# A fused cross-attention and routed-FFN kernel: the next group's q projected half a step earlier into a second buffer, routing positions one step later, two buffers of scaled rows, 71 expert tiles

### Which function is being tuned?

```python
def attention(query, key, value, mask, ...):        # H = 16 heads, DK = 16, 77 keys
    q, k, v = _proj(query, Wq, bq), _proj(key, Wk, bk), _proj(value, Wv, bv)
    scores = einsum('bhqd,bhkd->bhqk', q, k) / sqrt(DK)
    p = softmax(where(mask == 0, -1e9, scores))
    return einsum('bsd,ed->bse', merge_heads(p @ v), Wo) + bo

def ffn(x, ...):                                    # E = 8 experts, top K = 2
    scores = softmax(xt @ gate_w.T)
    top_vals, idx = top_k(scores, 2)
    xs = xt[:, None, :] * weights[:, :, None]
    for e in range(E):
        h  = silu(xs @ w1[e].T + b1[e])
        x2 = h @ w2[e].T + b2[e]
        x3 = xs @ w3[e].T + b3[e]
        y  = y + sum(x2 * x3 * (idx == e), axis=1)
    z = silu(xt @ sw1.T) * (xt @ sw2.T) @ sw3.T
    return y + z

x = x + attention(layernorm(x), ctx, ctx, mask, ...)
x = x + ffn(layernorm(x), ...)
```

### What was edited?

The q projection of group s + 1 is done in the middle of step s, into the one of two q buffers that the step does not read; the two layernorm transposes, the gate and the routing change their places in the lists of all engines accordingly. The statistics of the first layernorm (ln1) are taken two groups ahead. The ranks and positions of a group's routing come one step later. The rows scaled for the scatter have two buffers. The bias is added to the residual at the start of the next step. The number of expert tiles NT is 71 in place of 72. Buffers used only for the setup share their memory with the second q buffer.

```diff
-NT = (2 * TOK) // P + E
+NT = (2 * TOK) // P + E - 1
-        qT = sb1("qT", [P, 2, DC, GT], F32R)
+        qT_even = sb1("qT_even", [P, 2, DC, GT], F32R)
+        qT = (qT_even, qT_odd)
-        scaled = sb1("scaled", [P, 2 * TT, XW])
+        scaled = sb1("scaled", [P, 2, 2 * TT, XW])
...
# GpSimd
             def step(s, ffn, att, front):
-                if ffn:
-                    g = s - 1
-                    scale_shift(g, mv2, ve2, ng2, rs2, nm2, ln2_mv, ln2_ve, ln2_rs, ln2_nm, xn2_ok)
-                if front:
-                    scale_shift(s + 1, mv1, ve1, ng1, rs1, nm1, ln1_mv, ln1_ve, ln1_rs, ln1_nm, xn_ok)
-                if ffn and not (isinstance(g, int) and g == 0):
-                    scatter(g - 1)
-                if att:
-
-                    xr_in.wait(pool, s)
...
+                if ffn:
+                    add_bias(s - 1)
+                    scale_shift(s - 1, mv2, ve2, ng2, rs2, nm2, ln2_mv, ln2_ve, ln2_rs, ln2_nm, xn2_ok)
+                if s >= 2:
+                    scatter(s - 2)
+                if s + 2 < NG:
+                    scale_shift(s + 2, mv1, ve1, ng1, rs1, nm1, ln1_mv, ln1_ve, ln1_rs, ln1_nm, xn_ok)
...
# ScalarE
                 if tiles[0] == 0:
                     w_ok.wait(act, g)
-                    scat.wait(act, g - 1)
+                    scat.wait(act, g - 2)
...
                     probT_tile(s, 0, (1, 2))
+                if front:
+                    xnT_done.wait(act, s)
+                    normalise(s + 1, xa, rs1, nm1, ln1_nm, xn, xn_ok)
...
                     exp_tile(s, 1)
                     if behind:
                         scale_rows(s - 2, (2,))
+                    if front:
+                        q_done.wait(act, s)
+                        high(s + 1, xnT, GB, xnT_done, xnT_hi)
                     probT_tile(s, 1, (0,))
...
                     normalise(s - 1, x1, rs2, nm2, ln2_nm, xn2, xn2_ok)
+                if front:
...
+                    for c in range(DC):
+                        q_done.wait(act, s + 1, c)
+                        nc.scalar.activation(qT[(s + 1) % 2][:, HI, c, :], GB[c][:, :], ACT.Identity,
+                                             bias=bq_sb[:, c:c + 1]).then_inc(q_hi.sem, 1)
                 if att:
                     exp_tile(s, 2)
+                    probT_tile(s, 2)
...
# VectorE
                 if att:
                     norm(s, 0)
                     softmax(s, 2)
...
-                elif front:
-                    ln1(s + 1)
-                if att:
-                    norm(s, 1)
-                if ffn:
-                    low(s - 1, x2T, GB, x2T_hi, x2T_lo)
...
-                if att:
-                    softmax(s, 3)
-                if ffn:
-                    route_top(s - 1)
...
                 if front:
                     low(s + 1, xnT, GB, xnT_hi, xnT_lo)
...
                 if att:
-                    norm(s, 2)
-                if ffn:
-                    route_weights(s - 1)
-                    route_pos(s - 1, RKB)
...
+                    norm(s, 1)
+                if s >= 2:
+                    route_pos(s - 2, RKB)
                 if front:
                     for c in range(DC):
                         q_hi.wait(dve, s + 1, c)
...
                 if att:
+                    softmax(s, 3)
...
+                    norm(s, 2)
+                if ffn:
+                    low(s - 1, x2T, GB, x2T_hi, x2T_lo)
...
+                if s + 2 < NG:
+                    ln1(s + 2)
+                if ffn:
+                    route_top(s - 1)
+                    route_weights(s - 1)
...
                     norm(s, 3)
...
# TensorE
                     probs_V(s, 0)
-                    probs_T(s, 1, (0, 1, 2))
+                if front:
+                    xn_ok.wait(pe, s + 1)
+                    if ffn:
+                        x1_ok.wait(pe, g)
...
+                    transpose4(xn, GB, xnT_done)
+                if att:
+                    probs_T(s, 1, (0, 1))
+                    if s >= 2:
+                        pt_ev.wait(pe, s, 3 * 1 + 0)
+                        ranks(s - 2, RKB)
+                    probs_T(s, 1, (2,))
+                if front:
+                    xnT_lo.wait(pe, s + 1)
...
+                    q_half(s + 1, 0)
+                if att:
                     probs_V(s, 1)
+                if front:
+                    q_half(s + 1, 1)
...
+                if att:
+                    scores(s, 3)
+                    probs_T(s, 2, (0, 1))
+                if front and att:
+                    q_lo.wait(pe, s + 1)
                 if ffn:
                     xn2_T(g)
...
                 if att:
-                    scores(s, 3)
-                if att:
-                    probs_T(s, 2, (0, 1))
+                    probs_T(s, 2, (2,))
+                    probs_V(s, 2)
                 if ffn:
                     gate_logits(g)
...
-                if front:
-                    xn_ok.wait(pe, s + 1)
-                    if ffn:
-                        lgs_ok.wait(pe, g)
...
-                    transpose4(xn, GB, xnT_done)
-                if att:
-                    probs_T(s, 2, (2,))
-                    probs_V(s, 2)
-                    probs_T(s, 3, (0, 1))
...
-                    q_half(0)
-                if att:
-                    if ffn:
-                        pt_ev.wait(pe, s, 3 * 3 + 2 - 2)
-                        ranks(g, RKB)
-                    probs_T(s, 3, (2,))
-                if front:
-                    q_half(1)
...
+                if att:
+                    probs_T(s, 3, (0, 1, 2))
                     probs_V(s, 3)
```

More of the change, by code:

```diff
@@ L124, in xattn_ffn_kernel, with sb0 @@
         gate_f = sb1("gate_f", [P, DC, GW])
-        wk_sb = sb1("wk_sb", [P, DC, D])
-        wv_sb = sb1("wv_sb", [P, DC, D])
-        ctx_sb = sb1("ctx_sb", [P, DC, B, SK])
+        with ExitStack() as setup:
+            def sb0(name, shape, dt=F32):
+                return sb(name, shape, dt, setup)
+            wq_raw = sb0("wq_raw", [P, DC, D])
+            wk_sb = sb0("wk_sb", [P, DC, D])
+            wv_sb = sb0("wv_sb", [P, DC, D])
+            ctx_sb = sb0("ctx_sb", [P, DC, B, SK])
+            mask_i = sb0("mask_i", [P, B, SK], I32)
+            maskr_i = sb0("maskr_i", [P, B], I32)
+            valid = sb0("valid", [P, B, SK])
+            inval = sb0("inval", [P, B, SK])
+            validr = sb0("validr", [P, B])
+            cnt = sb0("cnt", [P, B])
+            noany = sb0("noany", [P, B])
+            cnt1 = sb0("cnt1", [P, B])
+            rcnt = sb0("rcnt", [P, B])
+            ksum = sb0("ksum", [P, DC, B])
+            kmean = sb0("kmean", [P, DC, B])
+            kraw = sb0("kraw", [P, DC, B, SK])
+            kval = sb0("kval", [P, DC, B, SK])
+            kfill = sb0("kfill", [P, DC, B, SK])
+            kT = sb0("kT", [P, DC, B, SK])
+        qT_odd = sb1("qT_odd", [P, 2, DC, GT], F32R)
+        sb1("setup_rest", [P, 7 * GT])
         wq_sb = sb1("wq_sb", [P, 2, DC, D], F32R)
@@ L176, in xattn_ffn_kernel @@
         attn = sb1("attn", [P, TT, D])
+        with ExitStack() as table:
+            past = sb("past", [P, NT, E], F32, table)
+            pastn = sb("pastn", [P, NT, E], F32, table)
         attnT = sb1("attnT", [P, 2, DC, GT], F32R)
@@ L343, in steps @@
         def steps(body):
-            body(-1, False, False, True)
-            body(0, False, True, True)
-            body(1, True, True, True)
+            for s in range(-1, NG):
+                body(s, s > 0, s >= 0, s + 1 < NG)
         def split_at(g, i):
@@ L422, in step @@
             def step(s, ffn, att, front):
+                if s + 2 < NG:
+                    xn_ok.wait(sp, s + 1)
+                    load_x(s + 2)
                 if ffn:
@@ L431, in step @@
                                  ).then_inc(x2t_out.sem, 16)
-                if front and not (isinstance(s, int) and s + 2 >= NG):
-                    xn_ok.wait(sp, s + 1)
-                    load_x(s + 2)
             steps(step)
[L438 to L441, removed]
             def load_raw(k):
@@ L523, in _ @@
             store_xz(NB - 1)
-            with sp.Fori(1, NT // NX - 1) as i:
-                for j in range(NX):
-                    next_xs(i, j)
+            for t in range(NX, NT - NX):
+                next_xs(t // NX, t % NX)
             for j in range(NX):
-                y_out[j].wait(sp, NT // NX - 1)
+                y_out[j].wait(sp, (NT - 1 - j) // NX)
             xz_out.wait(sp, NB - 1)
@@ new lines, in add_bias @@
+            def add_bias(g):
+                xr_in.wait(pool, g)
+                if g == 0:
+                    pool.wait_ge(s_bias, 16 * 4)
+                nc.gpsimd.tensor_tensor(xr[:, :, :], xr[:, :, :], bo_sb[:, :].unsqueeze(1).broadcast_to([P, TT, D]),
+                                        ALU.add).then_inc(xr_ok.sem, 1)
+            def step(s, ffn, att, front):
+                if s == -1:
```

(74 more changed lines are left out.)

84 lines of the change are left out of this document (23 added, 61 removed).

### Where does the old version spend its time?

How to read it: one execution, slowest core, us unless ns; L and a number is a source line. 1 busy time by engine, 2 the same in 40 slices (tenths; PEclk the granted TensorE clock), 3 DMA queues, 4 the chain that set the end, 5 groups by cost and what they waited for, 6 DMA issues and landing times.

```text
span 678.4 us, 13789 instructions
## 1 busy us (share of the span) xinstructions
PE 609.7 (90%) x4016; PEld 540.5 (80%) x4016; DVE 505.4 (75%) x1185; ACT 310.3 (46%) x634; POOL 228.4 (34%) x339
## 2 busy tenths in 40 slices
PE   5699989998999889898849989899999999999995
PEld 3598988887888888797838878788888788878884
DVE  4975878787887888877527767788888788866665
ACT  2144557574664738475643443343434334332231
POOL 3028202616070514352516501444444444430000
PEclk9899999999998989998978989999999999999999
DMA  8001222424242404146756865433333333328984
GB/s 255 29 2 32 71 85 64 157 64 157 63 157 63 141 17 149 41 148 225 273 225 217 309 220 181 142 102 110 96 110 98 95 109 94 109 91 286 318 288 150
DMA packets 58984, 94.00 MB, mean 139 GB/s; under 512 B 5801, under 2 KB 48169, under 8 KB 56617
## 3 DMA queue, kind: packets, MB, share of 16 engines
q1 hardware_dynamic: 50928, 72.68, 33.1%
q0 software_dynamic: 7184, 20.10, 8.1%
q10 hardware_dynamic: 808, 0.42, 0.3%
HBM read 54.22 MB, written 38.96 MB: 137 GB/s over the span
## 4 chain that ended last, share of the span: by engine, by line
PE 44%; DVE 17%; DMA 14%; issue 10%; ACT 8%; POOL 4%; SPq 1%; DVEq 0%; POOLq 0%; ACTq 0%
PE ps L1358 32%; DMA ys_scratch<-ye,yidx 8%; PE ps L1435 5%; PE ps L1424 3%; DMA xs<-xs_scratch 3%; DVE prob L1007 3%; DVE mx L1000 2%; DVE st L907 2%; DMA w_raw<-in_w 2%; DVE attnT L923 2%; ACT xn L713 1%; ACT probT L706 1%; ACT prob L698 1%; PE ps L1632 1%; POOL xs_scratch L623 1%
## 5 line engine op out<-in xcount | busy, mean ns | idle before, releaser
L1358 PE MATMUL ps<-we_sb,xsT 128*128 x432 | 111.8, 394 | 0.0
L679 POOL DMA_INDIRECT ys_scratch<-ye,yidx x72 | 70.6, 980 | 111.6 <-DMA ys_scratch<-ye,yidx 79.8
L1358 PE MATMUL ps<-x2t_sb,sw_sb 128*128 (+1 forms) x384 | 95.7, 400 | 0.0
L1358 PEld LDWEIGHTS ps<-we_sb,xsT 128*128 128x128 f32 x432 | 76.4, 189 | 12.4
L1358 PEld LDWEIGHTS ps<-x2t_sb,sw_sb 128*128 128x128 f32 x384 | 72.1, 194 | 14.1 <-issue 0.3
L1358 PE MATMUL ps<-kbd,qT 128*128 128x308 f32 (+2 forms) x384 | 71.3, 334 | 9.3 <-DVE qT L1161 7.9
L1435 PE MATMUL ps<-vblk,probT 128*128 128x102 f32 x640 | 78.9, 279 | 0.0
L1435 PEld LDWEIGHTS ps<-vblk,probT 128*128 128x128 f32 x640 | 76.5, 195 | 1.7 <-DVE attn L1028 0.2
L870 ACT ACTIVATE hT<-ps 128x256 fp32r<-128x256 f32 x72 | 27.7, 384 | 107.5 <-PE ps L1655 107.5
L706 ACT ACTIVATE probT<-ps 128x512 f32<-128x512 f32 (+1 forms) x96 | 47.3, 520 | 61.7 <-PE ps L1424 60.1
L623 POOL DMA_INDIRECT xs_scratch<-scaled,posi x64 | 65.3, 1020 | 25.1 <-issue 17.1
(11 more groups left out here) (154 smaller groups left out, 1051.0 us busy)
## 6 DMA issues: line engine op xcount, KB each, us to landing
xs<-xs_scratch SPq DMA_DIRECT2D x72, 130.0 KB, 2.1
x2t_scratch<-x2T SPq DMA_DIRECT2D x8, 1024.0 KB
x2t_sb<-x2t_scratch SPq DMA_DIRECT2D x8, 1024.0 KB, 7.6
xa<-in_x SPq DMA_DIRECT2D x8, 512.0 KB, 4.3
xr<-in_x SPq DMA_DIRECT2D x8, 512.0 KB, 4.7
x_scratch<-x SPq DMA_DIRECT2D x8, 512.0 KB, 3.1
x_sb<-x_scratch SPq DMA_DIRECT2D x8, 512.0 KB, 5.2
w_raw<-in_w SPq DMA_DIRECT2D x8, 512.0 KB, 4.3
```

The source lines that it names most:

```text
L679: pool.indirect_dma_start(ys_d, bass.IndirectOffsetOnAxis(yidx[:, j:j + 1], 0), ye[:, j, :], None).then_inc(y_out[j].sem, 16)
L1358: ins = nc.tensor.matmul(o, lhsT(a), rhs(b), start=first and n == 0, stop=last and n == len(PASSES) - 1, **kw)
```

### How fast was the old version?

| | |
|---|---|
| median of 3 executions | 681.48 us (680.51 to 684.44) |
| profiled execution | 680.22 us, span 678.4 us |
| busy: PE / PEld / DVE / ACT / POOL | 609.7 / 540.5 / 505.4 / 310.3 / 228.4 us |
| chain that ended last | PE 44%, DVE 17%, DMA 14%, issue 10%, ACT 8%, POOL 4% |
| stretch 210 to 250 us (inside the steps) | PE busy 35.93 us, DVE 32.46, ACT 23.76, granted clock 0.96 |
| stretch 350 to 400 us (behind the steps) | PE busy 41.26 us of 50, granted clock 0.84, DMA share 0.64 |
| stretch 400 to 550 us (expert tiles) | PE busy 144.35 us of 150, granted clock 1.00 |
| expert products, 72 tiles | PE busy 111.8 us (we_sb,xsT x432) and 69.5 us (we_sb,hT x432) |

### Did it help?

New time over old: 1.045, so slower.

The changed kernel takes 711.46 us (median of 4; 710.61 to 717.22) against 681.0 us before (median of 4; 679.27 to 684.44), a ratio of 1.045 with an interval of 1.0388 to 1.0513: 30 us slower. The prediction had 680 us and a range of 668 to 691. The profiled execution after is the longest of the four (717.22 us, span 713.6), so that the two spans differ by 35.2 us, some 5 us more than the medians.

A forecast was written before the change was run, and what follows sets the result against it. In the steps TensorE was taken to set the pace, held up by in-order neighbours. 681.5 + 8 (steps) - 5 (second buffer) - 3 (tile) = 681.5 us, with 1.5 us of clock recovery 680 us; range 668 to 691.

The forecast's parts named there:

- 2.4 us ahead of q: In each step, TensorE waits some 2.4 us for xnT's low half, behind norm 0 and tile 2's softmax on VectorE.
- 1.9 us ahead of the gate logits: In each step, the gate logits wait for norm 2 (0.7 us) and a 1.29 us subtraction: 1.9 us.
- 0.4 us for a copy: In each step, about 0.4 us of waiting for the probability copy behind xnT's high half.
- The three old waits of 1.85, 0.65 and 0.65 us: TensorE's waits in a step for q, the normalised rows and the copied gate logits; all 3.15 us should go.
- 1.3 us of added waiting a step: In the steps, 4.7 us of new waits against 3.15 removed, at most 0.3 more saved: plus 1.3, six times, about 8 us.
- 3.15 us in each of six, 19 us: Loss of waits in the six steps if VectorE is not late at the two new places.
- a gain of 1.5 us behind them: Behind the steps, TensorE's clock may recover a little where the idle stretch shrinks, put at 1.5 us.
- one step of 37.8 us: The step read before the change, in which TensorE waits three times for what the change moves.
- The strongest other way it named: VectorE not late at its two new places: steps lose 19 us, and with the other two terms 655 to 662 us.
- the two places: In each step, VectorE's new positions for the subtractions of xnT's low half and ahead of the gate logits.
- The second buffer of scaled rows: Behind the steps, ScalarE's last scaling and the shared FFN can start some 5 us earlier: minus 5 us.
- The tile: In the expert products, one tile less saves 2.5 us of products, with its transposes about 3 us.

### Why the prediction of 680 us was wrong

**The outcome and its cause.** The change made the kernel 30 us slower (711.46 against 681.0 us) because the new order of VectorE's and ScalarE's lists holds TensorE up twice in a step, ahead of q and ahead of the gate, and because TensorE's granted clock falls to half behind these two holds. One step takes 40.6 us, where before it took 34.5 us undisturbed and 36.1 us in the mean. In the traces the seven steps are 33.2 us longer: 10.5 us more idle time of TensorE, and 22.7 us more busy time for the same matmuls. The first 65 us of the kernel became 9.1 us longer as well (4.4 to 5.8 us in other runs with the same start), and the part behind the steps 7.3 us shorter. With the two subtractions that TensorE waits for (the low half of q's operand and that of the gate's) moved one place forward in VectorE's list, and one copy of ScalarE moved ahead of a scaling, and nothing else undone, a step took 34.0 us and the kernel 672.5 us, 39 us less.

**The waits: right in place, and the sum nearly right.** The prediction derived from the order of the lists that TensorE would wait 2.4 us ahead of q, 1.9 us ahead of the gate logits and 0.4 us for a copy. The trace has 1.15 + 0.81 us ahead of q, with the longer part for ScalarE's copy of the probabilities, which stands behind its copy of the high half of q's operand, and 2.00 us at the gate. The three old waits of 1.85, 0.65 and 0.65 us went as forecast. It forecast about 1.3 us of added waiting a step, 8 us in all; the added idle time of the seven steps is 10.5 us, of which 3.3 us are a wait for a load of the shared FFN in the last step. The new waits came to 25.8 us against the 28 us that its terms make in six steps; the three old ones had been 16.0 us in seven steps, of which 14.7 went, and not 3.15 us in each of six, 19 us.

**The step that failed: a wait was priced at its own length.** The prediction added 1.3 us to a step, six times, and called it 8 us. The seven steps grew by 33.2 us, and 22.7 us of that is no waiting at all but the same matmuls taking longer. It gave no price to what TensorE's clock does behind a wait inside the steps; the only clock term of its sum was a gain of 1.5 us behind them. In a step of the changed kernel TensorE was busy for 0.89 and then 1.15 us of two successive stretches of 2 us, and in the next stretch its granted clock is 0.50; six matmuls that take 1.65 us elsewhere then took 2.46, and 20 products took 3.20 us in place of 2.38. It happens again behind the gate's wait of 2.00 us. That this is clock and not the wait's own length was tested by filling the idle time with unused products that end about when the waits do: no data comes sooner, the granted clock of the step stays at 1.00, and a step takes 37.75 us instead of 40.6, the kernel 694.6 us. So of the 6.1 us over an undisturbed step, 2.9 are the low clock and 3.2 the waits and the order. Over the seven steps the filling took back 13.6 of the 33.2 us; the fills are work as well, and the wait for the load in the last step grew from 3.3 to 6.7 us. The Trainium skill, "TensorE: Matmul & The Clock Gate", section "Part 1: The HAM clock gate (the "warmup" mystery)", says that the low state is the default and that activity releases it, and that there are two levels; the trace agrees, with 0.50 behind the waits, 1.00 elsewhere, and values between (0.65, 0.76) only in stretches with a change in them. The Trainium skill, "TensorE: Matmul & The Clock Gate", section "A second HAM failure mode: psum-queue depth-cycling", tells of a kernel that idles briefly and often enough for its clock to swing; here a cluster of waits of 0.22, 1.15 and 0.81 us within 5 us came ahead of the fall, none of them over 1.2 us. The fall did not come each time: with only the gate's order put right the same three waits stayed, and the clock stood at 1.00 in one step of 36.5 us and fell in the next, which took 37.5 us.

**The baseline hid the same effect.** The prediction took one step of 37.8 us, with its 1.85 us wait for q, as every step before. Of the seven steps, three had no such wait and took 34.5 to 34.7 us; two had it (1.85 and 1.88 us) and the clock stayed at 1.00, 36.4 and 36.7 us; and two had it and the clock fell, 37.9 and 38.0 us. The step that it read had a low stretch of its own behind the wait: the first 12 matmuls of the scores took 3.58 us there, where they took 2.07 us behind the same wait in the step ahead of it:

```profile
168.38 2.07 PE L1358 MATMUL ps<-kbd,qT 128*128 128x462 f32 x12 [1.85 <-DVE qT L1161]
```

The difference could have said what a wait of 2 us may cost: 3.4 us in all, not 1.85. The four steps with the wait are also the four in which one small VectorE operation ahead of q, the product posM of the routing, took 3.1 us in place of 0.22, each time beside GpSimd's bias addition. The change moved that addition, and posM takes 0.22 us every time since. The wait for q in those four steps, 7.4 us in all and 10.7 us by the length of these steps over that of the other three, may thus have gone by the move of the addition alone; the runs do not separate it from the early q.

**The strongest other way it named was the gain, not the loss.** It held that if VectorE is not late at the two places the time would be 655 to 662 us. That condition was made true by hand, with the two subtractions moved forward, and gave 672.5 us, where the kernel before took 685 us on that chip: the seven steps took 246.8 us then (252.6 before), and the part from there to the first expert product 85 us (93.3 before). The estimate was at least 10 us too good. It took 19 us off the steps, and they lost 5.8 us, as in the last of them TensorE waited 7.1 us for a load that goes out later with the later gate, and as a step of 34.0 us gains at most 0.5 us on an undisturbed one. And the start was 6.2 us longer, which it had not looked at. A branch with a larger loss stood nowhere, and so the range ended at 691.

**The part behind the steps: right, and under-sized.** The second buffer of scaled rows was put at 5 us. With ScalarE's old wait alone put back, the stretch from the last attention's transposes to the first expert product went from 86.0 to 93.1 us: 7.1 us. ScalarE had waited 8.6 us there before the change, and TensorE's wait behind it went from 9.65 to 2.62 us; the 12 matmuls after that wait, which had run at the low clock, went from 2.93 to 1.69 us.

**The tile: saved and given back.** One tile's products are 2.5 us, and the prediction had 3 us for it. From the first expert product to the end the kernel took 268.0 us against 267.9. TensorE waited 7.0 us for loads of routed rows there and 5.0 before, and the last products ran at the low clock (2.78 us against 1.70); these two are 3.1 us together, as much as the gain that was forecast, but no run tested them.

**The start: not looked at.** The prediction said nothing of the first 65 us, which became 9.1 us longer in the profiled execution. The statistics of group 1's layernorm now stand ahead of the first softmax; TensorE waited 2.56 us for that softmax and was then at half clock for up to 10 us (granted clock 0.70, 0.50 and 0.77 in the three stretches of 5 us from 30 to 45 us). With the statistics put behind the softmax the wait fell to 0.85 us, and group 0's attention was done 2 to 6.5 us earlier, as the clock's fall differs between executions. The rest of the start's growth was not traced to a cause.

### What carries over to other kernels?

Price a wait of TensorE by the work behind it too: find in the trace equal groups of matmuls with and without a wait ahead, and take their difference in length as the rest of the price (here 2.9 us of clock on top of some 3 us of waits and order in a step). When work is moved in in-order lists, look for the operation that another engine waits for and that now stands behind one which waits for that same engine; such a knot is undone by exchanging two neighbours, here for 3.1 us a step at the gate, and a change that looks refuted by its time may only have one of these in it. Do not multiply one step by the number of steps: list all of them, as the seven here took 34.5 to 38.0 us, and a wait of 1.85 us stood in four only. A baseline with low stretches of its own hides both the cost and the gain.

### What did the runs show of the hardware?

One 128x128 float32 product of constants took about 0.24 us, as two passes of 0.12 us; eight of them (16 records of the trace) took 1.97 us in the gap ahead of the gate's product. With these and three more ahead of q, the granted clock stayed at 1.00 through both gaps of a step, which otherwise ended in 0.50.

The same wait does not always end in the same clock. The 1.85 us wait for q before the change was followed by scores of 2.07 us in one step and of 3.58 us in the next, for the same 12 matmuls.

A VectorE product of 128x64 elements with both operands in SBUF, the routing's posM, took 3.08 to 3.10 us in four of its 8 cases before, each time beside GpSimd's bias addition, and 0.22 to 0.23 us in the other four; after the change, which put the addition elsewhere, it took 0.22 us in all 8. One of the four (VectorE's row, then GpSimd's):

```profile
238.06 3.09 DVE L1088 TENSOR_TENSOR posM<-onehot,posA 128x64 f32<-128x64 f32 x1
```

```profile
238.69 2.36 POOL L640 TENSOR_TENSOR xr<-xr,bo_sb 128x1024 f32<-128x1024 f32 x1
```

All 8 cases (the row by tile, before and then after: count, then least, median and most in ns):

```profile
L1088 DVE TENSOR_TENSOR posM<-onehot,posA x8: 224/1652/3104, 94.5 to 358.0; 128x64 f32<-128x64 f32 x8
```

```profile
L1088 DVE TENSOR_TENSOR posM<-onehot,posA x8: 224/224/225, 137.1 to 393.5; 128x64 f32<-128x64 f32 x8
```

The four steps in which posM took 3.1 us are the four in which TensorE then waited 1.85 to 1.88 us for q: q's low half stands a few short operations behind posM in VectorE's list. In the other steps TensorE did not wait for q. The Trainium skill, "GPSIMD Engine Reference", section "1. Specifications", names contention of GpSimd with VectorE instructions that have two SBUF inputs; the two rows agree, 3.10 us at most against 0.22. Whether moving the addition alone would have removed the wait for q was not tried.
